# A graph, mixing and expert layer: the residual rows read from x in the token stage, the mixing bias as a third product

### Which function is being tuned?

```python
def _L0_mix_ref(x, Wqkv, Wout, bout):
    ...
    out = jnp.einsum('bhnd,bhde->bhne', q, dots) / n
    out = out.transpose(0, 2, 1, 3).reshape(b, n, HEADS * DIM_HEAD)
    return jnp.einsum('bnf,cf->bnc', out, Wout) + bout
...
xn = _layernorm(x, axis=-1)
x = x + _L0_gnn_ref(xn, edge_index, W, a_l, a_r) + _L0_mix_ref(xn[None], Wqkv, Wout, bout)[0]
x = x + _L0_ffn_ref(_layernorm(x, axis=-1)[None], gamma, beta, Wr, br, W1, b1, W2, b2)[0]
```

### What does the change do?

The edge loop no longer loads `x`, adds the bias on VectorE and stores the sum; the tensor `base_d`, its buffers and its semaphores go. The token loop loads the same rows from `x` itself; in the last block these are two transfers, since `x` ends within its last tile. The bias is loaded once as one row, and each of the 49 mixing products gets a third matmul: a row of ones (one partition, 128 columns) as weights and the bias row (one partition, 256 columns) as moving data, added in PSUM. In the stretches cut out, declarations go.

```diff
@@ edge_loop, sync
-                if u >= 6:
-                    sp.wait_ge(base_out[u % 6], 16 * (u // 6))
-                sp.dma_start(xi[:, u % 6, :], g.x[u * TP:(u + 1) * TP, :]).then_inc(xi_in[u % 6], 16)
-
-            def tile_out(u):
-                sp.wait_ge(base_made, u + 1)
-                sp.dma_start(g.base_d[u * TP:(u + 1) * TP, :], xi[:, u % 6, :]).then_inc(base_out[u % 6], 16)
...
@@ edge_loop, vector
-            def base(u):
-                v.wait_ge(xi_in[u % 6], 16 * (u // 6 + 1))
-                v.tensor_tensor(xi[:, u % 6, :], xi[:, u % 6, :], boutbc[:, :], ALU.add).then_inc(base_made, 1)
-
             def attention(u, n):
 
                 o = u - 1
-                if n == 6 and u < NT:
-                    base(u)
-                elif n == 3 and 0 <= o < NT:
+                if n == 3 and 0 <= o < NT:
...
@@ token_loop, sync
             for m in range(BLOCKS):
+                if m == 0:
+                    sp.dma_start(boutr[:, :], g.bout.unsqueeze(0)).then_inc(bout_in, 16)
                 if m >= 2:
                     sp.wait_ge(mix_ready, T * (m - 1))
                 sp.dma_start(xts[:, m % 2, :, :], g.xnt_d[:, :, m * T * 128:(m + 1) * T * 128]).then_inc(xts_in[m % 2], 16)
                 if m >= 2:
                     sp.wait_ge(norm_ready, m - 1)
-                sp.dma_start(base[:, m % 2, :, :], g.base_d[m * T * 128:(m + 1) * T * 128, :].rearrange("(t p) f -> p t f", p=128)).then_inc(base_in[m % 2], 16)
+                lo, hi = m * T, min((m + 1) * T, N // 128)
+                sp.dma_start(base[:, m % 2, 0:hi - lo, :], g.x[lo * 128:hi * 128, :].rearrange("(t p) f -> p t f", p=128)).then_inc(base_in[m % 2], 16)
+                if hi < (m + 1) * T:
+                    sp.dma_start(base[0:last_rows, m % 2, hi - lo, :], g.x[hi * 128:N, :]).then_inc(base_in[m % 2], 16)
...
@@ token_loop, tensor
                 for q in range(2):
-                    u = pe.matmul(mixed(i), xts[:, m % 2, q, c * 128:(c + 1) * 128], g.mixP[:, q, :], start=(q == 0), stop=(q == 1))
-                u.then_inc(mix_ready, 1)
+                    pe.matmul(mixed(i), xts[:, m % 2, q, c * 128:(c + 1) * 128], g.mixP[:, q, :], start=(q == 0), stop=False)
+                if i == 0:
+                    pe.wait_ge(bout_in, 16)
+                pe.matmul(mixed(i), g.ones[0:1, :], boutr[:, :], start=False, stop=True).then_inc(mix_ready, 1)
```

More of the change, by code:

```diff
@@ L164, in setup @@
         padi = sb("padi", [128, NB], I32)
-        zhl = sb("zhl", [NB * BR - N, D])
+        zhl = sb("zhl", [NB * BR - N, GH])
         abc = sb("abc", [128, 2, D])
@@ L200, in _ @@
             sp.dma_start(g.rid_d[128 * SW + 1:128 * SW + 2].unsqueeze(0), edge2[:, 1:2]).then_inc(g.filled, 16)
-            sp.dma_start(g.hl_d[N:NB * BR, :], zhl[:, 0:GH]).then_inc(g.filled, 16)
-            sp.dma_start(g.base_d[N:NB * BR, :], zhl[:, :]).then_inc(g.filled, 16)
+            sp.dma_start(g.hl_d[N:NB * BR, :], zhl[:, :]).then_inc(g.filled, 16)
             sp.wait_ge(ones_ready, 3)
@@ L208, in _ @@
             sp.dma_start(cnt[:, :, :], g.hist_d.rearrange("s b -> (s b)").partition_broadcast(128).rearrange("p (s b) -> p s b", s=2)).then_inc(cnt_in, 16)
-            sp.wait_ge(g.filled, 80)
+            sp.wait_ge(g.filled, 64)
             sp.wait_ge(g.late_in, 32)
@@ L667, in edge_loop @@
         mixA = lbc1.bitcast(F32).rearrange("p (q c) -> p q c", q=4)
-        boutbc = sb("boutbc", [TP, D])
         kc, vc, sq = sb("kc", [TP, 2, INNER]), sb("vc", [TP, 2, INNER]), sb("sq", [TP, 2 * INNER])
@@ L671, in edge_loop @@
         xt = sb("xt", [128, 4, 2, TP])
-        xi = sb("xi", [TP, 6, D])
         hls, hrc = sb("hls", [128, 2, 128]), sb("hrc", [128, 2, 128])
@@ L692, in edge_loop @@
         oht_ready, hl_ready, hls_ready = sem("oht_ready"), sem("hl_ready"), sem("hls_ready")
-        dz_ready, bout_in = sem("dz_ready"), sem("bout_in")
+        dz_ready = sem("dz_ready")
         k_ready, k_copied, v_ready, v_copied = sem("k_ready"), sem("k_copied"), sem("v_ready"), sem("v_copied")
@@ L696, in edge_loop @@
             sem("sq_ready"), sem("var_ready"), sem("kstd_ready"), sem("kvr_ready"), sem("scl_ready"), sem("vs_ready"), sem("dt_done"))
-        xt_in, xi_in, base_out = sems("xt_in", 4), sems("xi_in", 6), sems("base_out", 6)
-        base_made = sem("base_made")
+        xt_in = sems("xt_in", 4)
         hr_ready, t1_ready = sem("hr_ready"), sem("t1_ready")
@@ L724, in _ @@
             sp.dma_start(hl.rearrange("p (t h) -> p t h", h=GH), g.hl_d.rearrange("(t p) h -> p t h", p=128)).then_inc(hl_in, 16)
-            sp.dma_start(boutbc[:, :], g.bout.partition_broadcast(TP)).then_inc(bout_in, 16)
             sp.wait_ge(rid_ready, 1)
@@ L764, in _ @@
                 k = m % 2
-                for u in range(2 * m - 4, 2 * m - 2):
-                    if u >= 0:
-                        tile_out(u)
                 for u in range(2 * m, min(2 * m + 2, NT)):
@@ L780, in _ @@
                         locals_in(m + 1, hf)
[L781 to L784, removed]
         @block.gpsimd
@@ L813, in _ @@
             v.tensor_copy(lrow, lowi).then_inc(lrow_ready, 1)
-            v.wait_ge(bout_in, 16)
             v.wait_ge(hl_in, 16)
@@ L1217, in token_loop @@
         last_rows = N - (NB - 1) * 128
-        base = sb("tbase", [128, 2, T, D])
+        base, boutr = sb("tbase", [128, 2, T, D]), sb("boutr", [1, D])
         xf = sb("xf", [128, 3, T, XW])
@@ L1248, in token_loop @@
         xts_in, mix_ready, mix_read = sems("xts_in", 2), sem("mix_ready"), sem("mix_read")
+        bout_in = sem("bout_in")
         br_in, base_in, sent = sem("br_in"), sems("base_in", 2), sems("sent", 3)
@@ L1425, in residual @@
                 link(v.tensor_tensor(x, x, bc(rden[:, :, :].rearrange("p t h -> p (t h)").unsqueeze(2), [128, T * GH, GF]), ALU.mult))
-                v.wait_ge(base_in[k], 16 * (m // 2 + 1))
+                v.wait_ge(base_in[k], 16 * (m // 2 + 1 + (m == BLOCKS - 1)))
                 v.tensor_tensor(x, x, base[:, k, :, :].rearrange("p t (h f) -> p (t h) f", f=GF), ALU.add).then_inc(x2_ready, 1)
@@ L1830, in program @@
     g.hl_d = dram("hl_d", (NB * BR, GH))
-    g.base_d = dram("base_d", (NB * BR, D))
     g.w1g_d = dram("w1g_d", (NE, D, HID))
```

### What does the profiler show before the change?

One profiled execution on the slowest core, in us unless ns is written; L12 is line 12 of the kernel. 1 busy time (PEld: TensorE's weight loads), 2 busy tenths in 40 slices (PEclk: granted clock), 3 DMA queues, 4 the chain that ended last, 5 costly groups with the idle time before them and its releaser, 6 DMA issues. The chain is left out here.

```text
span 2306.1 us, 39417 instructions
## 1 busy us (share of the span) xinstructions
PE 1651.5 (72%) x7336; PEld 1068.8 (46%) x7337; DVE 1519.2 (66%) x4248; ACT 1062.0 (46%) x3527; POOL 1146.2 (50%) x1165
## 2 busy tenths in 40 slices
PE   5366653387877887887887887874651999999950
PEld 4222332154544554554554554553650666666630
DVE  5986775477777777777777777775770555555534
ACT  0122321267677676776776776761430222222210
POOL 0000003877777777777777777700774333333320
PEclk9556665588898888898988898887765999999985
DMA  2422334455555555554555555717533222222228
GB/s 65 138 72 77 92 82 125 128 156 143 144 158 144 144 159 143 147 154 141 153 149 144 150 152 149 116 13 259 186 113 123 61 63 64 64 64 64 64 88 278
DMA packets 192437, 284.25 MB, mean 123 GB/s; under 512 B 70890, under 2 KB 141310, under 8 KB 192019
## 3 DMA queue, kind: packets, MB, share of 16 engines
q0 software_dynamic: 55584, 147.22, 23.3%
q1 hardware_dynamic: 123928, 120.48, 17.8%
q10 hardware_dynamic: 12764, 14.79, 1.9%
HBM read 222.89 MB, written 59.49 MB: 122 GB/s over the span
## 5 line engine op out<-in xcount | busy, mean ns | idle before, releaser
L793 POOL DMA_INDIRECT all_store<-table_d,edges_colidx x832 | 860.2, 1034 | 632.4 <-DVE edges_colidx L801 379.2
L1171 ACT ACTIVATE edge_spare<-all_store,edge_w 128x65 f32<-128x65 f32 x2496 | 629.4, 340 | 71.3 <-PE bank L1125 68.6
L1125 PE MATMUL bank<-edge_spare 128*128 128x260 f32 x1664 | 541.7, 449 | 8.5 <-DVE edge_spare L854 3.9
L993 DVE TENSOR_TENSOR mix_acc<-mix_acc,bank 128x260 f32 x832 | 346.7, 417 | 246.2 <-PE bank L1125 167.8
L1125 PEld LDWEIGHTS bank<-edge_spare 128*128 128x128 f32 x1664 | 323.3, 216 | 110.3 <-issue 54.1
L1600 POOL DMA_INDIRECT ys_d<-expert_y,expert_goali x106 | 106.0, 1000 | 278.0 <-DVE expert_y L1714 266.6
L1628 PE MATMUL bank<-all_store,expert_xsT 128*128 x424 | 203.6, 603 | 2.1 <-ACT expert_xsT L1667 1.1
L1642 PE MATMUL bank<-all_store,expert_hT 128*128 x848 | 200.7, 379 | 1.0 <-DVE expert_hT L1699 1.0
L1694 DVE TENSOR_TENSOR expert_hb<-bank,expert_b1bc 128x512 f32<-128x512 f32 x106 | 73.3, 691 | 188.5 <-issue 105.2
L1088 PE MATMUL bank<-edge_hl,edge_spare 128*128 x832 | 99.3, 178 | 125.1 <-issue 119.5
L1290 POOL DMA_INDIRECT xs_d<-token_xf,token_posi x98 | 106.7, 1089 | 151.1 <-DVE token_posi L1490 121.6
(11 more groups left out here) (279 smaller groups left out, 2443.2 us busy)
## 6 DMA issues: line engine op xcount, KB each, us to landing
expert_xs<-xs_d SPq DMA_DIRECT2D x106, 128.0 KB
all_store<-table_d,edges_colidx POOLq DMA_INDIRECT x832
edges_sort<-lrow_d SPq DMA_DIRECT2D x26, 512.0 KB
edge_lbc<-lrow_d SPq DMA_DIRECT2D x26, 512.0 KB
table_d<-node_tab SPq DMA_DIRECT2D x50, 128.9 KB
token_xts<-xnt_d SPq DMA_DIRECT2D x7, 896.0 KB
token_tbase<-base_d SPq DMA_DIRECT2D x7, 896.0 KB
node_xin<-in_x SPq DMA_DIRECT2D x50, 125.0 KB
```

The source lines that it names most:

```text
L793: pool.indirect_dma_start(gat[:, c % RING, :], None, g.table_d, bass.IndirectOffsetOnAxis(ap=g.colidx[:, c:c + 1], axis=0)).then_inc(gathe ...
L993: v.tensor_tensor(a, a, AB[c % 4][:, 0:TW], ALU.add).then_inc(acc_done, 1)
L1125: pe.matmul(AB[c % 4][:, 0:TW], oh[:, (c // 4) % 2, c % 4, :], rhs[:, c % 6, :], start=True, stop=True).then_inc(agg_done, 1)
L1171: ins = act.activation(rhs[:, c % 6, h * HW:(h + 1) * HW], gat[:, c % RING, h * HW:(h + 1) * HW], ACT.Copy, scale=w[:, m % 2, j:j + 1])
```

### What were the times without the change?

| what | value |
|---|---|
| time, median of 3 runs | 2307.29 us (2306.09 to 2312.62) |
| the profiled execution: its own time | 2307.7 us |
| the profiled execution: its span | 2306.1 us |
| TensorE matmul busy | 1651.5 us, 72% |
| VectorE busy | 1519.2 us, 66% |
| ScalarE busy | 1062.0 us, 46% |
| GpSimd busy | 1146.2 us, 50% |
| granted TensorE clock, mean | 0.811 |
| moved by DMA | 284.25 MB |

### Faster or slower?

The edit cost 4.2% of the run time.

The changed kernel takes 2406.69 us (median of 4 runs, 2403.92 to 2409.74) against 2309.13 us for the kernel before in the same session: ratio 1.0422, 95% interval 1.04 to 1.0444. It is slower by about 97 us. The profiled execution's span is 2406.4 us, against 2306.1.

The account below looks back on a forecast made before the run. It held that no engine is full in the edge loop and that order binds the token loop. From 2307.3 us it took 11 for the edge loop and added 29 for the token loop: 2325 us, range 2302 to 2340.

Parts of the forecast that it names:

- The step that failed: Token loop: two more matmul records per tile, near 0.38 us each, 0.76 us a tile, set by columns, not partitions.
- The ring: Token loop: each block runs TensorE's seven tiles, the choice, the scales, then next rows; 41 added products inside cost 31 us.
- 29 us for the token loop: Token loop: 31 us for 41 products, less about 4 overlapping VectorE's statistics, plus 2 for the first eight.
- 11 us back out of 20.6: Edge loop: of 20.6 us of VectorE additions removed, about 10 return in chunk 22; with less DMA, 11 us less.
- The strongest way to the other side: VectorE paces every edge-loop chunk, returning 20.6 us; third matmul fills TensorE's gaps, costing 8: 2295 us; chance of faster 0.13.

Follow-up runs that it names:

- dense: The changed kernel with the third product on all 128 partitions, weights 1/128 and the bias on every partition: 2326.18 us, ratio 1.0063.

### Why was the prediction wrong?

**The cause.** The mixing product of each of the 49 tiles got a third matmul that names one partition, and with it TensorE's granted clock stayed at its lower level (0.50, 1.2 of 2.4 GHz) through the whole token loop, where it averages 0.67 in the kernel before. That slows every product there, not only the added one: TensorE was busy 218.5 us of the token loop against 98.1, and the loop took 303.8 us against 208.5. With the third product alone put into the kernel before, the time was 2405.24 us against 2310.35. With the same product on 128 partitions, 127 of them zero, the changed kernel took 2326.03 us, its token loop 216.2 us at a mean clock of 0.72. Of the 95.3 us, 87.6 (303.8 less 216.2) are thus the single partition's, and 7.7 (216.2 less 208.5) what the product costs when it names all partitions.

Not all of the 87.6 us is the clock. Beside a product that names fewer partitions TensorE also loads weights later. These rows are the weight loads of the third product with one partition, with 128 and with 64 (busy us, mean ns, idle us before them):

```profile
L1335 PEld LDWEIGHTS bank<-token_boutr,all_ones 1*128 1x128 f32 x98 | 24.4, 308 | 31.9 <-issue 31.9
...
L1336 PEld LDWEIGHTS bank<-token_boutr,all_ones 128*128 128x128 f32 x98 | 21.1, 216 | 3.7
...
L1336 PEld LDWEIGHTS bank<-token_boutr,all_ones 64*128 64x128 f32 x98 | 21.4, 271 | 27.4 <-issue 27.4
```

With 128 partitions these loads ran beside the product ahead; with one or 64 the weight side stood idle before them. At one and the same clock (0.50, one execution with both kinds of block) the mixing products and the third product of a tile took 2.56 us with 128 partitions and 2.99 with one; at 1.00 a whole tile took 1.92 us with 128 and 2.31 with 64. About 0.4 us a tile makes some 20 us over 49 tiles, an estimate from these rows. The larger part of the 87.6 us is then the clock; no run isolates the two.

Nor does any run show what holds the clock down, the few partitions themselves or the time that the array loses by the later loads. The record leans to the partitions: at 0.50 a tile took the same 4.33 us with one partition and with 64, yet the clock rose in four of seven blocks with 64 and in none with one. Between 64 and 128 both differ.

**The step that failed.** The prediction priced the 49 matmuls as two records a tile, "near 0.38 us each at the higher clock, 0.76 us a tile", on the argument that the columns and not the partitions set their time. It took the clock as given: the kernel before ran most of its busy time in the token loop at the upper level (median record of the mixing products 379 ns), and the sum had no term for losing that. In the changed kernel that median was 634 ns, and the mean of the same records, whose time was not in the sum at all, went from 448 to 640 ns. The argument on the columns holds for the shortest records at the lower level, 629 ns on one partition and 631 on 128 in the same loop. It does not hold for the product among its neighbours: its records came to 710 ns on average, where those of the mixing products came to 640.

**The ring.** The prediction said that TensorE's seven tiles, the choice, the scales and the next rows follow one another, so that time added to the tiles is added to the block. That held, and it is why the clock costs so much: VectorE waited 124.8 us before adding the mixing products, against 21.6 before. The size for the product itself, 29 us for the token loop, was too large even for the product on 128 partitions: the loop grew by 7.7 us (zeros) and 9.9 us (dense), though the product was busy for 32.5 us with zeros. The traces say where most of that went. TensorE's busy time in the loop grew by 20.9 us only (98.1 to 119.0), at a mean clock of 0.72 against 0.67, and its idle time fell by 13.2, of which 7.1 in the wait for the first rows of the experts (57.2 to 50.1 us) and 2.7 in that for normalised rows (14.8 to 12.1). By the medians of the whole kernel the product on 128 partitions costs more, 14 us (2326.03 and 2326.18 against 2311.79 without a third product), as the edge loops of the profiled executions also differ with the same code (1162.0 and 1158.7 us against 1150.8). The split above is good to some microseconds, not to tenths.

**The edge loop.** The prediction counted 11 us back out of 20.6, on VectorE's additions that stood ahead of pieces for which TensorE waits. Nothing came back: all of the change but the third product took 2311.79 us against 2310.35, ratio 1.0012 (0.9996 to 1.0027). TensorE's wait for VectorE ahead of these pieces was 54.0 us before and 55.1 us after, so the additions had not been what it waited for; and without the third product VectorE's wait before adding the chunks' sums grew by 21.3 us in a stretch from which 18.5 us of its work had gone. In the six profiles without the bias additions the edge loop took 1150.8 to 1165.9 us, in the two with them 1153.6 and 1155.8. One row is worse in all six: the second pair of large products of each mixing tile took 875 to 919 ns a record instead of 828 and 829, 8 to 17 us more over the loop, as more of the records were as long as at the lower clock (median 1057 to 1061 ns there, 672 and 708 with the additions). So VectorE's additions may have paced nothing, or may have given back some time that these products then took; no run isolates it.

**The rest.** That the rows loaded from x cost as much as those of `base_d` held: without the third product the token loop took 207.5 us. The strongest way to the other side, that the third product would fill TensorE's gaps for 8 us, gave the right size in the token loop for a product with 128 partitions, and the wrong one for the product that was there. That the predicted 2325 us is what the kernel with 128 partitions took (2326 us) is luck: the 11 us did not come back, and the product cost about half of the 29.

The Trainium skill says in "TensorE: Matmul & The Clock Gate", Part 1, that "the default state is throttled, and activity releases the throttle". The kernel before agrees, going from 0.55 to 1.00 once it is busy; the changed kernel differs, since there TensorE was busy 20.00 of 20 us by the profile and the clock stayed at 0.50. The Trainium skill says on the same page, under "Why this matters for your kernels", that a single matmul on 32 partitions takes the same time as one on 128. No run here has 32; the shortest records on one partition and on 128, 629 and 631 ns at the lower level, agree, and the means among full products, 710 and 640 ns, do not.

### What carries over to other kernels?

A bias added as a product of one row of ones is not priced by its own columns alone: look at the granted clock of the stretch that it goes into, and ask whether the stretch lives from the upper level. If such a product must stand among full ones, fill the unused partitions with zeros: here that was worth 80 us of 2406 with the same sum computed. Even so the change as a whole gained nothing here (2326.03 us against 2310.35). And work taken from an engine that waits before its next step is only worth something if the row of that wait shrinks; read what ends the wait, not the engine's share.

### What did the runs show of the hardware that was not expected?

- TensorE busy without a gap for 20 us stayed at 0.50 with a product of one partition in each tile (28 and 29 records in 10 us), and stood at 0.96 to 1.00 with 128 partitions named, 127 of them zero (62 to 66 records in 10 us). The number of partitions that the product names counted, not what the added moving data hold; whether it counts by itself or by the later weight loads isn't isolated.
- It is local and goes both ways: with the third product on 128 partitions for every other block and on one for the blocks between, the clock was 0.94, 0.50, 0.94 and 0.50 in one execution.
- With 64 partitions it was neither: 0.50 in one block, 0.86 in a 10 us stretch of the next, and a rise in four of the seven blocks.
- At one clock level a product of few partitions among full ones took longer than one of 128: 2.99 against 2.56 us for the products of a tile at 0.50, and the weight side stood idle 31.9 us before the 98 loads of the added product, against 3.7.
